# Windowed attention in a decoder layer: heads 4 to 7 on half-size tiles of TensorE

### What does this kernel compute?

```python
DILATIONS = [1, 1, 2, 2, 4, 4, 8, 8]            # one for each of 8 heads, K = 64 keys in a window
offsets = jnp.arange(K) - (K - 1) // 2
idx = arange(Lq)[None, :, None] + offsets[None, None, :] * dil[:, None, None]
valid = (idx >= 0) & (idx < Lq)
scores = jnp.einsum('bhld,bhlkd->bhlk', q, k_win)
scores = jnp.where(valid[None], scores, -1e9)
attn = softmax(scores)
out = jnp.einsum('bhlk,bhlkd->bhld', attn, v_win)
return out.reshape(B, Lq, HEADS * DH) @ Wc.T + bc
```

### What does the change do?

For odd n (heads 4 to 7) the mask, the scores and the softmax take 64 keys for each query in place of 128, and the products are made on parts of TensorE: mask and scores in two column tiles (64 queries each, 128 features contracted), the weighted values in four tiles (64 keys contracted, 64 features). The two halves of the keys go to two PSUM banks, `tpB` and `pj1`, which are now halves of one tensor; so the transposes of the next group's tokens, which write `tpB`, wait until the last weighted values have been read. The normalization of odd n is one instruction instead of two, the low halves of odd n two instead of one. The masks of dilations 4 and 8 are stored for the 64 keys of a query's half.

```diff
+        pair = ctx.enter_context(nc.psum_tensor("pair", [P, 2, 512], F32))
+        tpB, pj1 = pair[:, 0], pair[:, 1]
...
+                    if n % 2 == 1:
+                        pool.tensor_tensor(pn2h, p2h, inv2[:, 1].unsqueeze(2).to_broadcast([P, 4, HALF]), ALU.mult)\
+                            .then_inc(norm2, 2)
+                        continue
...
-                        last = act.activation(p2[:, s, i, :], sc[s][:, i * P:(i + 1) * P], ACT.Exp,
+                        last = act.activation((p2[:, 0], p2h)[s][:, i, :], logit(s)[:, i, :], ACT.Exp,
...
-                        dve.transpose(dst, pn2[:, 1].rearrange("p a b -> p (a b)")).then_inc(blocks_turned, 1)
+                        dve.transpose(pT2h.rearrange("p a b -> p (a b)"), pn2h.rearrange("p a b -> p (a b)"))\
+                            .then_inc(blocks_turned, 1)
...
+                    for out, x, hi in ([(attended(oTl, m), products(m), attended(oTh, m))] if m % 2 == 0 else
+                                       [(attended(oTl, m)[:, a], products(m)[:, a], attended(oTh, m)[:, a]) for a in range(2)]):
+                        last = dve.scalar_tensor_tensor(out=out, in0=x, scalar=MID, in1=hi, op0=ALU.mult, op1=ALU.subtract)
...
-                        dve.tensor_reduce(nm2[:, s, :], sc[s][:].rearrange("p (b t) -> p b t", b=4), AX, ALU.max,
-                                          negate=True).then_inc(neg2, 1)
+                        dve.tensor_reduce(nm2[:, s, :], logit(s), AX, ALU.max, negate=True).then_inc(neg2, 1)
...
+                        for a in range(2):
+                            rows_ = slice(a * HALF, (a + 1) * HALF)
+                            pe.matmul(logit(1)[rows_], identb[:, rows_],
+                                      masks[:, 3:5, 0:HALF].unsqueeze(2).to_broadcast([P, 2, 2, HALF]),
+                                      start=True, stop=True, skip_group_check=True)
...
+                        for a in range(2):
+                            ta = slice(b * P + a * HALF, b * P + (a + 1) * HALF)
+                            last = pe.matmul(logit(1)[a * HALF:(a + 1) * HALF, i, :], qT[:, h0 + i, ta], kT[:, h0 + i, ta],
+                                             start=False, stop=True, skip_group_check=True)
...
+                        if m % 2 == 1:
+                            pe.sem_inc(waited, 1)
...
+                            for a in range(2):
+                                keys = slice(a * HALF, (a + 1) * HALF)
+                                for c in range(2):
+                                    dims = slice(c * HALF, (c + 1) * HALF)
+                                    last = pe.matmul(products(1)[dims, a, i, :],
+                                                     v2[keys, b, h * DH + c * HALF:h * DH + (c + 1) * HALF],
+                                                     pT2h[keys, i, :], start=True, stop=True)
...
                     if n == 11 and more:
+                        pe.wait_ge(pj_free[1], PJ * g + PROJ + 4)
                         turn_tokens(g + 1)
```

More of the change, by code:

```diff
@@ L25 @@
 WIN = 64
+HALF = P // 2
 E, HID = 8, 512
@@ L166, in decoder @@
         outs = sb("outs", [P, B * D])
+        p2h, pn2h, pT2h = (t[:, 1, 0:2, :].rearrange("p a (c k) -> p (a c) k", k=HALF) for t in (p2, pn2, pT2))
         room = Room(outs)
@@ L191, in decoder @@
         wqf = qT[:, 0:4, :].rearrange("p a b -> p (a b)").rearrange("p (c n) -> p c n", c=KC)
-        tpA, tpB, pj0, pj1, sc0, sc1, ov, op = (
-            bank(n) for n in ("tpA", "tpB", "pj0", "pj1", "sc0", "sc1", "ov", "op"))
+        tpA, pj0, sc0, sc1, ov, op = (bank(n) for n in ("tpA", "pj0", "sc0", "sc1", "ov", "op"))
+        pair = ctx.enter_context(nc.psum_tensor("pair", [P, 2, 512], F32))
+        tpB, pj1 = pair[:, 0], pair[:, 1]
         pj, sc = (pj0, pj1), (sc0, sc1)
@@ L233, in decoder, with logit, products, attended @@
         part_hi, part_lo = sem("part_hi"), sem("part_lo")
+        def logit(s):
+            if s == 0:
+                return sc0[:].rearrange("p (h t) -> p h t", h=4)
+            return sc1[:, 0:4 * HALF].rearrange("p (h t) -> p h t", h=4)
+        def products(m):
+            if m % 2 == 0:
+                return pj0[:].rearrange("p (h t) -> p h t", h=4)
+            return pair[:, :, 0:4 * HALF].rearrange("p a (h t) -> p a h t", h=4)
+        def attended(o, m):
+            view = o[:, (m // 2) % 2, 4 * (m % 2):4 * (m % 2) + 4, :]
+            return view if m % 2 == 0 else view.rearrange("p h (a t) -> p a h t", a=2)
         x_t = x.rearrange("(g b) p d -> g p b d", b=GB)
@@ L461, in back @@
                     pool.wait_ge(inv2_done, 8 * g + n + 1)
+                    if n % 2 == 1:
+                        pool.tensor_tensor(pn2h, p2h, inv2[:, 1].unsqueeze(2).to_broadcast([P, 4, HALF]), ALU.mult)\
+                            .then_inc(norm2, 2)
+                        continue
                     for k in (slice(0, 2), slice(2, 4)):
-                        pool.tensor_tensor(pn2[:, n % 2, k], p2[:, n % 2, k],
-                                           inv2[:, n % 2, k].unsqueeze(2).to_broadcast([P, 2, P]), ALU.mult)\
+                        pool.tensor_tensor(pn2[:, 0, k], p2[:, 0, k],
+                                           inv2[:, 0, k].unsqueeze(2).to_broadcast([P, 2, P]), ALU.mult)\
                             .then_inc(norm2, 1)
@@ L655, in back @@
                         m = n - 4
-                        hh = 4 * (m % 2)
                         if m >= 4:
@@ L659, in back @@
                         act.wait_ge(pj_full[m % 2], PJ * g + PROJ + m // 2 + 1)
-                        copy(oTh[:, (m // 2) % 2, hh:hh + 4, :].rearrange("p a b -> p (a b)"), pj[m % 2][:], MID)\
-                            .then_inc(o_hi, 1)
+                        copy(attended(oTh, m), products(m), MID).then_inc(o_hi, 1)
                     if more and n == 8:
@@ L1272, in transposed @@
                 def transposed(m):
-                    dst = pT2[:, m % 2].rearrange("p a b -> p (a b)")
                     if m % 2 == 0:
@@ L1280, in transposed @@
                     if m % 2 == 0:
-                        dve.tensor_copy(dst, tpA[:]).then_inc(tpA_free, 1)
+                        dve.tensor_copy(pT2[:, 0].rearrange("p a b -> p (a b)"), tpA[:]).then_inc(tpA_free, 1)
                     else:
-                        dve.transpose(dst, pn2[:, 1].rearrange("p a b -> p (a b)")).then_inc(blocks_turned, 1)
+                        dve.transpose(pT2h.rearrange("p a b -> p (a b)"), pn2h.rearrange("p a b -> p (a b)"))\
+                            .then_inc(blocks_turned, 1)
                 def outputs_low(m):
-                    hh = 4 * (m % 2)
                     dve.wait_ge(o_hi, 8 * g + m + 1)
[L1288 to L1291, removed]
+                    for out, x, hi in ([(attended(oTl, m), products(m), attended(oTh, m))] if m % 2 == 0 else
+                                       [(attended(oTl, m)[:, a], products(m)[:, a], attended(oTh, m)[:, a]) for a in range(2)]):
+                        last = dve.scalar_tensor_tensor(out=out, in0=x, scalar=MID, in1=hi, op0=ALU.mult, op1=ALU.subtract)
+                    last.then_inc(pj_free[m % 2], 1)
                 if more:
@@ L1691, in scores @@
                         pe.wait_ge(sc_free[s], (SC[0] * g + 1, SC[1] * g)[s] + n // 2)
-                    pe.matmul(sc[s][:], identb[:],
-                              masks[:, 1 + 2 * (n % 2):3 + 2 * (n % 2), :].unsqueeze(2).to_broadcast([P, 2, 2, P]),
-                              start=True, stop=True, skip_group_check=True)
+                    if s == 0:
+                        pe.matmul(logit(0), identb[:], masks[:, 1:3, :].unsqueeze(2).to_broadcast([P, 2, 2, P]),
+                                  start=True, stop=True, skip_group_check=True)
+                    else:
+                        for a in range(2):
+                            rows_ = slice(a * HALF, (a + 1) * HALF)
+                            pe.matmul(logit(1)[rows_], identb[:, rows_],
+                                      masks[:, 3:5, 0:HALF].unsqueeze(2).to_broadcast([P, 2, 2, HALF]),
+                                      start=True, stop=True, skip_group_check=True)
                     if n == 0:
@@ L1699, in scores @@
                             pe.wait_ge(pj_free[i % 2], PJ * g + PROJ - 1 + i // 2)
-                        last = pe.matmul(sc[s][:, i * P:(i + 1) * P], qT[:, h0 + i, t], kT[:, h0 + i, t],
-                                         start=False, stop=True, skip_group_check=True)
+                        if s == 0:
+                            last = pe.matmul(logit(0)[:, i, :], qT[:, i, t], kT[:, i, t],
+                                             start=False, stop=True, skip_group_check=True)
+                            continue
+                        for a in range(2):
+                            ta = slice(b * P + a * HALF, b * P + (a + 1) * HALF)
```

(18 more changed lines are left out.)

### What did one profiled run look like?

How to read it: one execution, slowest core, us unless ns; L and a number is a source line. 1 busy time by engine, 2 the same in 40 slices (tenths; PEclk the granted TensorE clock), 3 DMA queues, 4 the chain that set the end, 5 groups by cost and what they waited for, 6 DMA issues and landing times.

```text
span 488.8 us, 11222 instructions
## 1 busy us (share of the span) xinstructions
PE 456.2 (93%) x3683; PEld 319.2 (65%) x3683; DVE 353.8 (72%) x843; ACT 280.4 (57%) x716; POOL 174.3 (36%) x184
## 2 busy tenths in 40 slices
PE   8799999999999999999999998989699999999980
PEld 3346468956458976546895654778576687788850
DVE  5936466786876779697678779798667885655567
ACT  4444656616547635655751666554567677878740
POOL 1230125040203304011504020234336876777640
PEclk9979999999999999999999999999999999999996
DMA  8901000034330031621004323509114238223566
GB/s 323 376 21 45 0 2 0 4 129 120 140 130 0 0 129 43 215 84 46 1 0 129 104 111 132 227 22 365 48 36 132 62 118 285 80 88 87 141 229 249
DMA packets 20410, 54.40 MB, mean 111 GB/s; under 512 B 3365, under 2 KB 9774, under 8 KB 19600
## 3 DMA queue, kind: packets, MB, share of 16 engines
q1 hardware_dynamic: 16336, 43.34, 25.0%
q0 software_dynamic: 3744, 9.47, 6.7%
q10 hardware_dynamic: 288, 1.05, 0.6%
HBM read 37.00 MB, written 17.76 MB: 112 GB/s over the span
## 4 chain that ended last, share of the span: by engine, by line
PE 60%; issue 17%; DVE 15%; POOL 4%; DVEq 1%; DMA 1%; ACT 1%; POOLq 0%; ACTq 0%
PE pj L1491 17%; PE op L1744 8%; PE pj L1834 4%; PE pj L1725 4%; PE tpB L1844 3%; PE tpA L1844 3%; PE sc L1700 2%; POOL pn L463 2%; PE ov L1752 2%; PE op L1834 2%; PE sc L1834 2%; PE sc L1667 2%; PE sc L1596 1%; PE tpB L1846 1%; PE tpA L1846 1%
## 5 line engine op out<-in xcount | busy, mean ns | idle before, releaser
L1491 PE MATMUL pj<-up,up_f 128*128 128x512 f16 x480 | 110.8, 387 | 6.2 <-DVE rope L946 3.5
L1491 PEld LDWEIGHTS pj<-up,up_f 128*128 128x128 f16 x480 | 46.4, 99 | 64.5 <-issue 6.9
L682 ACT ACTIVATE p<-sc,nm 128x128 f32<-128x128 f32 x128 | 45.3, 368 | 37.5 <-DVE nm L1317 37.3
L463 POOL TENSOR_TENSOR pn<-p,inv 128x256 f32<-128x256 f32 x64 | 37.9, 612 | 79.4 <-DVE inv L1270 79.4
L481 POOL DMA_INDIRECT cst<-rows,src_row x39 | 47.7, 1224 | 21.1 <-issue 7.4
L432 POOL TENSOR_TENSOR rstd<-veps,nhalf 128x4 f32<-128x4 f32 (+1 forms) x13 | 12.7, 974 | 104.5 <-DVE veps L782 104.2
L553 ACT ACTIVATE down<-pj,bias 128x512 f32<-128x512 f32 x48 | 32.5, 685 | 30.3 <-PE pj L1491 30.3
L492 POOL DMA_INDIRECT picked<-wch,dst_row x39 | 40.7, 1043 | 24.5 <-issue 9.2
L1491 PE MATMUL pj<-up_f,up 128*128 128x512 f16 x192 | 43.6, 379 | 0.0
L1744 PE MATMUL op<-wch,outs 128*128 128x256 f16 x240 | 40.2, 273 | 0.0
L1725 PE MATMUL pj<-pT,v 128*128 128x128 f32 x256 | 34.4, 279 | 1.3 <-DVE outs L1288 0.8
(11 more groups left out here) (273 smaller groups left out, 1018.3 us busy)
## 6 DMA issues: line engine op xcount, KB each, us to landing
raws<-in_staged SPq DMA_DIRECT2D x12, 512.0 KB, 5.4
split<-halved SPq DMA_DIRECT2D x12, 512.0 KB, 3.4
down<-split SPq DMA_DIRECT2D x4, 1024.0 KB, 8.7
rows<-row SPq DMA_DIRECT2D x4, 528.0 KB
small<-in_x SPq DMA_DIRECT2D x4, 512.0 KB, 3.6
up<-in_ctx SPq DMA_DIRECT2D x4, 512.0 KB, 4.8
v<-in_w SPq DMA_DIRECT2D x2, 1024.0 KB, 9.2
resid<-outs SPq DMA_DIRECT2D x4, 512.0 KB, 2.8
```

The source lines that it names most:

```text
L463: pool.tensor_tensor(pn2[:, n % 2, k], p2[:, n % 2, k], inv2[:, n % 2, k].unsqueeze(2).to_broadcast([P, 2, P]), ALU.mult)\
L682: last = act.activation(p2[:, s, i, :], sc[s][:, i * P:(i + 1) * P], ACT.Exp, bias=nm2[:, s, i:i + 1], scale=1.0, accum_out=sum2[:, s, i:i ...
L1491: last = pe.matmul(out, w(c), v(c), start=(i == 0), stop=(i == len(terms) - 1))
```

### What were the times without the change?

| | |
|---|---|
| time, median of 3 (lowest, highest) | 489.1 us (489.07, 490.45) |
| profiled execution: its time, its span | 490.64 us, 488.8 us |
| TensorE matmuls busy | 456.2 us, 93% of the span |
| TensorE weight loads busy | 319.2 us, 65% |
| VectorE busy | 353.8 us, 72% |
| ScalarE busy | 280.4 us, 57% |
| GpSimd busy | 174.3 us, 36% |
| mean granted TensorE clock | 0.984 |

### Did it help?

Change in run time: -1.5%.

The changed kernel takes 481.5 us (median of 4, 480.62 to 482.9) against 489.77 us for the kernel before beside it: 8.3 us less, a ratio of 0.9847 with a 95% interval of 0.9823 to 0.9871. The profiled execution's span is 478.8 us.

What follows compares the result with a forecast made beforehand. The prediction took TensorE to bound the back stages; tiled scores gain 5 to 7 us, values about nothing, the rest little, so about 5 us off: 484.5 us, range 478.5 to 490.5.

Steps and rivals of the forecast that it cites:

- TensorE bounds the back stages: Back stages: TensorE runs without a gap, so time saved in the 16 odd steps reaches the end almost whole.
- tiled weighted values bring about nothing: Odd steps' weighted values, 0.89 us before: from 5 us gained to 6 us lost in all, expected about nothing.
- 36 ns a record: Router logits' 16 column-tiled records take 0.58 us, 36 ns each; at that price the values' 32 records need 1.15 us.
- tiled scores bring 5 to 7 us: Odd steps' mask and scores: from 1.11 us to 0.67 to 0.81 us, gaining 5 to 7 us over 16 steps.
- the shorter vector work lies beside TensorE: Odd steps' maxima, exponentials and block transpose get shorter but lie beside TensorE; no gain was counted for them.
- the new wait ahead of the token transposes costs little: Before the next group's token transposes: the new wait has a whole projection in front and should cost little.
- The strongest way to the other side: Records keep some 36 ns and tiling changes cost twice: values lose 8 us, scores win 5 us, 492 us; slower 0.12.

Runs made afterwards that it cites:

- the six kernels with other output: Changed kernel with odd-step scores, values or both at full width, scores of two steps, or wider vector work, altering heads 4 to 7's output; 485.2 to 487.6 us.

### Why was the prediction right in direction and too small?

The kernel gained 8.3 us (489.8 to 481.5 us), and 5 us had been forecast. The main cause of the gain is that TensorE's products in the odd steps (heads 4 to 7) got shorter by running in tiles: with the tiles kept, and the maxima, exponentials, normalization and transposes put back to their old width, the kernel took 482.0 us and kept 7.8 of the 8.3 us, and 6.1 of the 7.7 us that the four back stages had lost. In the other direction, products that nobody reads, added to TensorE alone, made the changed kernel 0.8 us slower for each us.

- **That TensorE bounds the back stages: right as a bound, too simple as a rule.** The prediction let the saved time of all 16 steps reach the end almost whole. Mask, scores and weighted values of an odd step cost 2.00 us before (1.11 + 0.89) and 1.32 us after (0.69 + 0.63); three changes of tiling, charged to the neighbours, take back 0.30 us. That leaves 0.38 us a step, 6.1 us in all, where the back stages lost 7.73 us. But the steps don't count alike. With full-width scores in steps 1 and 3 alone the stages grew by 0.19 us altogether, because the softmax of step 2 holds the mask of step 4 in any case; in steps 5 and 7 by 1.25 us.
- **That tiled weighted values bring about nothing: the step that failed.** The prediction had allowed from 5 us gained to 6 us lost, by the 36 ns a record that it took from the router's four column tiles, and settled on zero. The 36 ns are the whole 0.58 us of those 16 records divided by 16, with the changes of tiling at the ends in them. In the trace those records start four at a time, about 0.11 us apart, with 128 columns each; the records of the new values start four at a time, 58 ns apart, with 64 columns each. So columns set the pace, not a price for each record. The 32 records of a step take 0.63 us, against 0.89 us at full width; less the 0.10 us for the change ahead of them, 0.16 us a step is freed. With values alone put back to full width the stages grew by 2.0 us, the largest gain that the forecast lacked.
- **That tiled scores bring 5 to 7 us: too much.** A step's mask and scores fell from 1.11 to 0.69 us from start to start, but the prediction charged one change of tiling, 0.12 us, and there are two: 0.09 us ahead of the mask and 0.11 us on the values behind stand outside the 0.69 us. That leaves 0.22 us a step, where 0.30 to 0.44 us had been forecast. Put back to full width alone, in all odd steps, scores cost only 1.4 us of stages: in steps 1, 3 and 5 TensorE waits after them, 0.27 us for a projection's eviction, 0.73 us for exponentials, 0.29 us for VectorE. So the forecast had one term too high and another too low; that its sum came as near as it did is in part luck.
- **That the shorter vector work lies beside TensorE: nearly right with the tiles in, wrong without them.** With tiles it is worth 0.5 us in time and 1.6 us in the back stages, 1.4 us of this in the last one. With the products back at full width it still took 4.0 us off the stages, and beside the padded products its old width cost 3.5 us. The profile before had the sign: the weighted values of step 5 waited 0.31 us for a block transpose that stood behind 0.69 us of row maxima on VectorE. The rows that the prediction read ended with the transposes ahead of these values; one row further the values start only 0.67 us behind them, where four records need 0.44 us. Because tiles and short vector work shorten the same wait, their gains overlap: the stages fall by 6.1 us with the tiles alone, by 4.0 us with the vector work alone, by 7.7 us with both.
- **That the new wait ahead of the token transposes costs little: right.** A projection of 24 products lies in front of it, the trace shows no idle time there, and the stretch from those transposes to the next back stage is 48.50 us against 48.49 us.
- **The strongest way to the other side, values that lose 0.5 us a step:** changes of tiling do cost on the way in and out, about 0.1 us on each neighbour and 0.17 us inside the values' own stretch, but the records don't keep 36 ns, and the values come out 0.16 us ahead.

What stays open: the last back stage alone lost 1.4 us with the vector work at its old width, the others hardly anything; VectorE has other work there, but this was not isolated. Whether the six kernels with other output had a longer expert part because of where their tokens went was not tested either.

### What carries over to other kernels?

When an operand is block-diagonal, run the blocks as tiles of TensorE, and cost a tiled step by the starts in the trace: its columns, divided among the tiles that run side by side, at the pace of the full array, and 0.1 to 0.2 us for each change to or from the full array; here the changes took back more than half of what the columns saved. Then look at what each step waits for, because time freed ahead of a wait on an unchanged chain is lost, and two savings that end the same wait don't add. An experiment that changes the output can change later work that depends on the data; pad or repeat work so that the output stays, and measure what the padding really added.

### What did the runs show of the hardware that was not expected?

- Small float32 tiles ran side by side at the pace of their columns: records of four 64x64 tiles with 64 columns started four every 58 ns, against 111 ns for one record of 128 columns on the full array. What was lost was lost at the changes: 32 such records take 8 x 58 ns = 0.46 us at that pace and took 0.63 us from start to start, so the values came out 0.89 / 0.63 = 1.4 times faster, where the pace alone would give 1.9 times. In a pair of steps the columns would have saved 0.97 us, and four changes to and from the full array took 0.59 us of it back.
- An exponential of 128x64 took 322 ns where one of 128x128 takes 365 ns, and the row maxima of 128x256 took 423 ns against 688 ns for 128x512: halving the width saves ScalarE little and VectorE much.
